# Attention's opening in halves with a new order of its first key copies; in the local blocks the last tile's roots, turns, scores and exponentials reordered

### What is the reference?

```python
# attention, 16 heads of 8
q = (x @ Wq.T + bq).reshape(b, s, 16, 8) * 8 ** -0.5      # k, v alike, unscaled
probs = softmax(einsum('bqhd,bkhd->bhqk', q, k))
out = einsum('bhqk,bkhd->bqhd', probs, v).reshape(b, s, 128) @ Wo.T + bo

# local block, twice: 8 heads of 64, windows of 64 tokens
q, k, v = split(shift_token(x) @ wqkv, 3)
q, k = rotary_xpos(l2norm(q) * qs, l2norm(k) * ksc)
x = x + local_attention(q, k, v) @ wo      # each window sees itself and the one before
h = layernorm(shift_token(x)) @ w1 + b1
a, g = split(h, 2)
x = x + (a * gelu(g)) @ w2 + b2
```

### What was edited?

In attention, normalising, turning, copying and projecting go by halves of two tiles; the selectors of groups 1 to 3 are placed later on ScalarE; and the keys of group 0 are spread as head 1 then 3 on ScalarE and head 0 then 2 on VectorE, the first scores waiting only for heads 0 and 1. In the local blocks the inverse roots of tile 3 move from GpSimd to VectorE, right after the tile's sum of squares. TensorE turns tile 3 and takes its scores ahead of the output turn of tile 0 and the probability turn of tile 2. ScalarE copies tile 3's q and k before the exponentials of tile 2, and leaves the copy of tile 2's turned probabilities to VectorE, whose own list is reordered.

```diff
@@ -113,20 +113,6 @@
         last.then_inc(done, 1)
     else:
         link(dve, c, last)
-
-
-def rsqrt_plain_steps(pool, c, v, y, t, done):
-
-    link(pool, c, pool.tensor_scalar(y.bitcast(I32), v.bitcast(I32), -0.5, float(MAGIC), ALU.mult, ALU.add))
-    for first, (scale, shift) in ((True, (1.0, -10.0 / 3.0)), (False, (-0.5, 1.5))):
-        link(pool, c, pool.tensor_tensor(t[0], y, y, ALU.mult))
-        link(pool, c, pool.tensor_tensor(t[0], t[0], v, ALU.mult))
-        link(pool, c, pool.tensor_scalar(t[1], t[0], scale, shift, ALU.mult, ALU.add))
-        if first:
-            link(pool, c, pool.tensor_tensor(t[1], t[1], t[0], ALU.mult))
-            link(pool, c, pool.tensor_scalar(t[1], t[1], 0.375, 5.0 * 0.375, ALU.mult, ALU.add))
-            link(pool, c, pool.tensor_tensor(y, y, t[1], ALU.mult))
-    pool.tensor_tensor(y, y, t[1], ALU.mult).then_inc(done, 1)
 
 
 def rsqrt_power(pool, m, ready, done, v, y):
...
@@ -273,7 +259,7 @@
     prob, osb = sb("prob", [P, 3, GH, S]), sb("osb", [P, 2, S])
     rec = sb("rec", [P, NT, GH])
     norm, norm_y, norm_next = (TokenNorm(nc, ctx, f"a_norm{n}", phase) for n in ("", "_y", "_next"))
-    WARM_NEXT = 6
+    WARM_NEXT, XT = 6, (OUT, SC + 3)
     tile = lambda t: slice(t * P, (t + 1) * P)
     half = lambda h: slice(h * HALF, (h + 1) * HALF)
     rows = lambda j, n: slice(QUAD * j, QUAD * j + n)
@@ -327,6 +313,8 @@
                     pe.wait_ge(s.act_served, group_item(g, 0) + 1)
                     pe.wait_ge(s.keys_spread, 2)
                 elif g < 2 and u == (g == 0):
+                    if g == 0:
+                        pe.wait_ge(s.keys_late, 1)
                     pe.wait_ge(s.act_served, group_item(g, 1) + 1)
                 elif u == 0:
                     pe.wait_ge(s.act_served, group_item(g, 0) + 1)
@@ -423,14 +411,17 @@
             keep_warm(m, pe, spare, 8)
             for t in range(NT):
                 pe.wait_ge(s.xn_done, t + 1)
-                last = pe.transpose(ps[:, OUT, tile(t)], xn[:, t, :], m.ident[:])
-            last.then_inc(s.x_turned, 1)
+                last = pe.transpose(ps[:, XT[t // 2], tile(t % 2)], xn[:, t, :], m.ident[:])
+                if t % 2:
+                    last.then_inc(s.x_turned, 1)
             keep_warm(m, pe, spare, 3)
             pe.wait_ge(m.loaded_early, 16 * m.loads_early)
             pe.wait_ge(s.scaled, 2)
-            pe.wait_ge(s.xn_copied, 1)
-            pe.matmul(ps[:, SC, :], wq_scaled[:], flat(xnT[:]), start=True, stop=True).then_inc(s.q_ready, 1)
-            pe.matmul(ps[:, SC + 1, :], m.wk[:], flat(xnT[:]), start=True, stop=True).then_inc(s.k_ready, 1)
+            for h in range(2):
+                pe.wait_ge(s.xn_copied, h + 1)
+                pair = flat(xnT[:, 2 * h:2 * h + 2, :])
+                pe.matmul(ps[:, SC, half(h)], wq_scaled[:], pair, start=True, stop=True).then_inc(s.q_ready, 1)
+                pe.matmul(ps[:, SC + 1, half(h)], m.wk[:], pair, start=True, stop=True).then_inc(s.k_ready, 1)
             pe.wait_ge(m.loaded, 16 * m.loads)
             for t in range(NT):
                 last = pe.matmul(ps[:, SC + 2, tile(t)], xnT[:, t, :], m.wv[:], start=True, stop=True)
@@ -504,9 +495,11 @@
                                    bias=m.ones_rows[:, 0:1]).then_inc(s.act_served, 1)
                     return
                 act.wait_ge(s.zeroed, g + 1)
-                for j in range(2 - 2 * g, GH):
+                for j in (1, 3) if g == 0 else range(GH):
                     own = rows(j, QUAD)
                     last = act.activation(kz[own, g, j, :], ps[own, bank, :], ACT.Identity, bias=m.ones_rows[own, 0:1])
+                    if g == 0 and j == 1:
+                        last.then_inc(s.keys_spread, 1)
                 last.then_inc(s.act_served, 1)
 
             def place_selectors(g):
@@ -536,18 +529,18 @@
             act.wait_ge(m.loaded_early, 16 * m.loads_early)
             act.activation(wq_scaled[:], m.wq[:], ACT.Copy, scale=HD0 ** -0.5).then_inc(s.scaled, 1)
             act.activation(bq_scaled[:], m.bq[:], ACT.Copy, scale=HD0 ** -0.5).then_inc(s.scaled, 1)
-            act.wait_ge(s.x_turned, 1)
-            act.activation(flat(xnT[:]), ps[:, OUT, :], ACT.Copy).then_inc(s.xn_copied, 1)
+            for h in range(2):
+                act.wait_ge(s.x_turned, h + 1)
+                act.activation(flat(xnT[:, 2 * h:2 * h + 2, :]), ps[:, XT[h], 0:HALF], ACT.Copy).then_inc(s.xn_copied, 1)
             act.wait_ge(m.loaded_sel, 16)
             act.wait_ge(s.sel_zeroed, 1)
-            for g in range(2):
-                place_selectors(g)
+            place_selectors(0)
             act.wait_ge(s.scaled, 2)
-            act.wait_ge(s.q_ready, 1)
+            act.wait_ge(s.q_ready, 2)
             act.activation(qh[:], ps[:, SC, :], ACT.Identity, bias=bq_scaled[:, 0:1]).then_inc(s.q_high, 1)
-            act.wait_ge(s.k_ready, 1)
+            act.wait_ge(s.k_ready, 2)
             act.activation(kh[:], ps[:, SC + 1, :], ACT.Identity, bias=m.bk[:, 0:1]).then_inc(s.k_high, 1)
-            place_selectors(2)
+            place_selectors(1)
             act.wait_ge(m.loaded, 16 * m.loads)
             copy_group_q(0)
             copy_group_k(0)
@@ -555,6 +548,7 @@
             act.wait_ge(s.set_pool, 2)
             act.activation(va[:, :, :, 0:HD0], ps[:, SC + 2, :].rearrange("p (t h d) -> p t h d", t=NT, d=HD0),
                            ACT.Copy).then_inc(s.v_copied, 1)
+            place_selectors(2)
             place_selectors(3)
             for n in range(SLOTS):
                 if n in Q_SLOT:
@@ -586,7 +580,8 @@
             pool.memset(va[:, :, :, HD0:HD0 + 1], 1.0).then_inc(s.set_pool, 1)
             pool.memset(kz[:, 0, :, :].bitcast(F32), 0.0).then_inc(s.zeroed, 1)
             pool.wait_ge(s.half_set, 1)
-            norm.invert(m, pool)
+            for h in range(2):
+                norm.invert_half(m, pool, h, h + 1)
             pool.wait_ge(s.xn_done, NT)
             for g in range(1, NGROUP):
                 pool.memset(kz[:, g, :, :].bitcast(F32), 0.0).then_inc(s.zeroed, 1)
@@ -647,10 +642,10 @@
 
             dve.memset(sel[:].bitcast(F32), 0.0).then_inc(s.sel_zeroed, 1)
             dve.wait_ge(m.loaded_x, 16)
-            norm.of(dve, chain, lambda t: x[:, t, :])
-            for t in range(NT):
-                dve.tensor_scalar(xn[:, t, :], x[:, t, :], norm.mean_var[:, t, 0:1], norm.root[:, t:t + 1],
-                                  ALU.subtract, ALU.mult).then_inc(s.xn_done, 1)
+            for h in range(2):
+                norm.stats_half(dve, chain, lambda t: x[:, t, :], h)
+            for h in range(2):
+                norm.normalise_half(dve, lambda t: x[:, t, :], xn, s.xn_done, h, h + 1)
             dve.wait_ge(s.q_high, 1)
             dve.scalar_tensor_tensor(out=ql[:], in0=ps[:, SC, :], scalar=bq_scaled[:, 0:1], in1=qh[:].bitcast(F32),
                                      op0=ALU.add, op1=ALU.subtract).then_inc(s.q_split, 1)
@@ -660,10 +655,10 @@
             dve.wait_ge(m.loaded, 16 * m.loads)
             dve.wait_ge(s.k_grouped, 1)
             dve.wait_ge(s.zeroed, 1)
-            for j in range(2):
+            for j, spread in ((0, s.keys_spread), (2, s.keys_late)):
                 own = rows(j, QUAD)
                 dve.tensor_scalar(kz[own, 0, j, :], ps[own, EX + group_item(0, 1) % 3, :], m.ones_rows[own, 0:1], None,
-                                  ALU.add).then_inc(s.keys_spread, 1)
+                                  ALU.add).then_inc(spread, 1)
             def add_folded():
                 dve.wait_ge(s.fold_bias_ready, 1)
                 for at in range(6 * L1):
@@ -750,7 +745,7 @@
         "h_done down_ready y_done next_ready x_done set_pool set_dve tables z_done bias_done "
         "exp_half turned_half copied_half p_copied_1 f_measured f_rooted "
         "late_copied")
-    chain, pool_chain = Count(phase.one("dve")), Count(phase.one("pool"))
+    chain = Count(phase.one("dve"))
     w, x, y = m.layer[l], m.x, m.y
     h_in, h_f, h_scaled, r_row = (sb(n, [P, S]) for n in ("h_in", "h_f", "h_scaled", "r_row"))
     rot, swap, sq = sb("rot", [P, NT, 2, INNER]), sb("swap", [P, 2, 2, INNER]), sb("sq", [P, 2, 2, INNER])
@@ -773,7 +768,6 @@
     SC = lambda t: 4 if t % 2 == 0 else 0
     scores = lambda t: ps[:, SC(t):SC(t) + 2, :].rearrange("p a (c k) -> p (a c) k", c=4)
     heads = lambda a: a.rearrange("p j (h d) -> p j h d", h=H1)
-    POOL_ROOTS = 3
 
 
     WARM_IN, WARM_DOWN, WARM_NEXT = 1, 8 if last_layer else 2, (4, 6)
@@ -896,13 +890,13 @@
                     pe.wait_ge(s.o_scaled, t)
                 if t == NT - 1:
                     pe.wait_ge(s.copied_half, 1)
-                elif t == 1:
-                    pe.wait_ge(s.p_copied_1, 1)
+                elif t:
+                    pe.wait_ge(s.p_copied_1, t)
                 else:
-                    pe.wait_ge(s.p_copied, t // 2 + 1)
+                    pe.wait_ge(s.p_copied, 1)
```

(29 more changed lines are left out.)

### What does the profiler show before the change?

The page is one execution under the profiler, slowest core; times in us unless marked ns, Lnnn a source line. Parts: engine busy times, 40 slices in busy tenths (PEclk is TensorE's granted clock), DMA queues, the critical chain, the costliest instruction groups (busy, mean ns, idle before and its releaser), DMA issues. The chain is left out here.

```text
span 306.2 us, 7297 instructions; the slowest of 8 cores (304.4 to 306.2 us)
## 1 busy us (share of the span) xinstructions
PE 263.0 (86%) x2846; PEld 204.6 (67%) x2846; DVE 207.6 (68%) x550; ACT 142.4 (47%) x297; POOL 103.9 (34%) x160
## 2 busy tenths in 40 slices
PE   5899999999968887799989877999898968767982
PEld 5667766667544455698854556988776967656972
DVE  5397767661068998776758987768749896323845
ACT  2878666666432647672626486724226304003030
POOL 6911546667022655303016453030322222001201
PEclk9999999999999888888888888888867567555799
DMA  4967576000000500000005000000000000000001
GB/s 116 202 207 217 109 180 190 2 1 2 2 0 1 120 2 2 1 3 0 2 1 120 2 1 2 2 0 2 2 0 2 2 0 5 4 5 2 0 0 34
DMA packets 11154, 11.85 MB, mean 39 GB/s; under 512 B 4976, under 2 KB 7920, under 8 KB 11120
## 3 DMA queue, kind: packets, MB, share of 16 engines
q1 hardware_dynamic: 10832, 11.13, 14.3%
q10 hardware_dynamic: 288, 0.26, 0.2%
HBM read 8.77 MB, written 0.26 MB: 29 GB/s over the span
## 5 line engine op out<-in xcount | busy, mean ns | idle before, releaser
L635 DVE TENSOR_REDUCE a_negm<-ps 128x2 f32<-128x1024 f32 x32 | 38.0, 1221 | 14.0 <-PE ps L338 13.7
L521 ACT ACTIVATE a_prob<-ps 128x512 f32<-128x512 f32 x64 | 34.1, 604 | 9.2 <-PE ps L360 9.2
L204 PE MATMUL ps<-ident 128*128 128x128 f32 x146 | 23.5, 321 | 6.9 <-DMA ident<-in_ident 3.6
L204 PEld LDWEIGHTS ps<-ident 128*128 128x128 f32 x146 | 22.2, 233 | 8.2 <-DMA ident<-in_ident 3.6
L360 PE MATMUL ps<-a_qx,a_kz 128*128 128x256 f32 x128 | 25.5, 305 | 2.0 <-ACT a_prob L521 1.5
L1079 ACT ACTIVATE b_prob<-ps,b_low_scaled,b_root 128x128 f32<-128x128 f32 x64 | 23.3, 483 | 6.1 <-DVE b_low_scaled L1235 6.1
L360 PEld LDWEIGHTS ps<-a_qx,a_kz 128*128 128x128 f32 x128 | 19.8, 189 | 7.0 <-ACT a_prob L521 4.1
L1159 POOL TENSOR_TENSOR b_rot<-b_rot,b_swap 128x1024 f32<-128x1024 f32 x8 | 18.9, 2362 | 15.0 <-DVE b_swap L1211 15.0
L338 PE MATMUL ps<-a_kz,a_qg 128*128 128x512 f32 x64 | 22.1, 426 | 0.5 <-DVE a_kz L665 0.4
L814 PE MATMUL ps<-b_wqkv,b_h_in 128*128 128x512 f32 x32 | 17.9, 687 | 1.5 <-DVE b_h_in L1324 1.0
L1557 PE MATMUL ps<-c_w_taps,c_xp 128*128 128x256 f32 (+1 forms) x64 | 17.4, 454 | 1.3 <-ACT c_xp L1844 1.3
(11 more groups left out here) (359 smaller groups left out, 645.8 us busy)
## 6 DMA issues: line engine op xcount, KB each, us to landing
b_past<-b_v SPq DMA_DIRECT2D x14, 128.0 KB, 2.4
b_wqkv<-in_b_wqkv SPq DMA_DIRECT2D x2, 768.0 KB, 7.4
c_w_taps<-in_c_taps SPq DMA_DIRECT2D x1, 768.0 KB, 5.1
b_w<-in_b_w SPq DMA_DIRECT2D x2, 341.0 KB, 8.2
b_wo<-in_b_wo SPq DMA_DIRECT2D x2, 256.0 KB, 8.1
b_direct<-in_b_direct SPq DMA_DIRECT2D x2, 256.0 KB, 4.9
b_swap<-in_b_swap SPq DMA_DIRECT2D x2, 256.0 KB, 4.9
a_kz<-a_kg SPq DMA_DIRECT2D x8, 64.0 KB, 2.0
```

The source lines that it names most:

```text
L204: pe.matmul(m.ps[:, bank, at:at + P], m.ident[:], m.ident[:], start=True, stop=True)
L521: act.activation(prob[:, q % 3, j, :], ps[:, EX + exp_item(e) % 3, :], ACT.Exp).then_inc(s.act_served, 1)
L635: dve.tensor_reduce(negm[:, g, qt, j:j + 2], ps[:, bank:bank + 2, :], AX.X, ALU.max, negate=True).then_inc(s.dve_served, 1)
```

### What were the times without the change?

| | value |
|---|---|
| time, median of 2 runs | 308.88 us (308.67 to 309.1) |
| profiled execution: time / span of its slowest core | 308.12 / 306.2 us |
| spans of all cores | 304.4 to 306.2 us |
| busy share of the span | PE 86%, DVE 68%, ACT 47%, POOL 34% |
| mean granted clock | 0.832 to 0.846 of full speed |
| local block 0 (95 to 152 us): PE, DVE, ACT, POOL busy | 50.82, 46.92, 33.27, 20.15 us; clock 0.83 |
| 115 to 138 us | 19.40, 18.79, 16.36, 8.03 us; clock 0.81 |
| 0 to 16 us | 11.45, 7.42, 8.76, 11.98 us; clock 1.00 |

### What did the forecast say?

The prediction took the touched stretches to be bound by chains of dependent short steps, not one engine's work. From 308.88 us it took 2.0 for the opening and 1.2 for two local blocks: 305.7, with clock 306.0 us, range 304.3 to 308.0.

### What happened to the run time?

The edit cost 1.4% of the run time.

The changed kernel takes 313.37 us (median of 7 runs) against 308.86 us for the kernel before; the ratio is 1.0142, 95% interval 1.0122 to 1.0163. The prediction was 306.0 us with a range of 304.3 to 308.0: slower instead of faster and far outside the range, though within 2% of the kernel before.

What follows compares the result with a forecast made beforehand.

Steps and rivals of the forecast that it cites:

- tile 3 be turned 2.5 us sooner: Local blocks: with VectorE doing nine root steps, the last turns start near 123.5 us, some 2.5 us earlier.
- each local block gains 0.6 us: Local blocks: the earlier weighing of the third tile leaves 0.6 us a block, 1.2 us in two.
- 2.0 us from the opening: Start of attention: halves and one key copy ahead of the first score save about 2.0 us, which carries through attention.
- About 1.9 us with gaps: Local blocks: VectorE's nine root steps of 0.17 us for the last tile take about 1.9 us with gaps.
- Stepping through the new orders: Local blocks, old durations: last maximum at 127.4 instead of 130.01 us, third tile's weighing at about 131.8 instead of 132.47.
- may give a little back: Local blocks: TensorE's granted clock, 0.81 to 0.83, may cost a little, so 305.7 becomes 306.0 us.
- Slack of 1.52 us before the last maximum: Local blocks: VectorE, given the roots and the third tile's probability copy, has 1.52 us of slack before the last maximum.
- the forecast 0.75: Start of attention: one key copy instead of two ahead of the first score saves 0.75 us.
- the halves: Start of attention: overlapping half copies, multiplications, roots and turns, with one selector copy off the way, save 1.2 us together.
- the selector copy of 0.63 us: Start of attention: one selector copy of 0.63 us comes off the way, part of the estimated 1.2 us.
- The rival, 310 us: Local blocks wait for VectorE, costing 1.5 us or more each, giving 310 us; slower by over 2% had chance 0.02.

### Why was the prediction wrong?

The prediction said that moving the last tile's inverse roots from GpSimd to VectorE lets tile 3 be turned 2.5 us sooner, that VectorE has slack for it, and that each local block gains 0.6 us; with 2.0 us from the opening that made 306.0 us. Measured were 313.37 us against 308.86, ratio 1.0142. That this is within 2%, as forecast with a chance of 0.93, is no merit of the working, in which no step led to a loss of this size.

**The main cause: the roots on VectorE stand ahead of the work that TensorE waits for.** With nothing but the roots moved to VectorE beside the new opening, the kernel took 312.61 us, where the new opening alone took 306.84 and the kernel before 308.21 on the same chip. These medians have no interval, but blocks compared at one clock level agree: on cores at 0.81 of full speed the two blocks together took 126.3 to 127.5 us with only the roots moved, 125.2 to 127.7 in the changed kernel and 121.5 to 122.7 in the kernel before. Nine small steps hold VectorE for 2.9 us just before it sums tile 0's denominators and takes tile 2's maxima. Everything behind comes later, and TensorE stands still for 2.7 us with the old order of turns, or 1.4 and 1.6 us with the new one. At the usual clock level of 0.81 a block took 62.5 to 62.6 us instead of 60.8 where the clock didn't fall.

Point by point:

- *"About 1.9 us with gaps" for the roots.* This is the term of the sum that failed. They took 2.9, since the first step, a 128x16 clamp, lasted 1.3 us. It waited until GpSimd's addition, two inputs in SBUF, was over, and with the roots put behind VectorE's next instruction it took 0.12 us. That exchange gave back 1.2 of the 1.8 us that block 1 had lost at full clock, and 1.2 of 2.1 in block 0. The Trainium skill's page "SBUF — State Buffer", section "SBUF: two separate sides", says that GpSimd and a VectorE instruction in a 2-port mode share one port pair under an exclusive lock, held for the whole instruction. By that rule a small step waits for the rest of a long addition. The trace agrees: the step ended within 0.04 us of the addition; which mode the step ran in, no run shows. The kernel before had the same wait in small. Tile 2's first step took 0.29 us there and ended at 114.49, when GpSimd's addition ended (112.11 + 2.36 = 114.47), where tile 0's, with no addition beside it, took 0.17:

```profile
112.11 2.36 POOL L1159 TENSOR_TENSOR b_rot<-b_rot,b_swap 128x1024 f32<-128x1024 f32 x1 [1.49 <-DVE b_swap L1211]
114.20 0.29 DVE L791 TENSOR_SCALAR b_sums<-b_sums 128x16 f32<-128x16 f32 x1
```

For tile 3 the prediction put the step near 119.75 us, when GpSimd's addition (118.78 + 2.37) had 1.4 us to go.

- *Stepping through the new orders, tile 2's weighing starts at 131.8 instead of 132.47 us.* It started at 134.48, in a block that began 0.97 us sooner, so 3.0 us later than before and 3.65 later than forecast. Beside the 1.15 us of the wait above, the step-through overlooked that the first output projection uses a bank which VectorE's copy of tile 2's probabilities must first free. It put the projection (1.33 us) ahead of that copy, but it ran behind it, after 1.6 us of idle TensorE. The rest is the clock. The three, 1.15, 1.33 and 1.28 us, make 3.76, near the 3.65. Set against the forecast's own gain of 0.67 us, the first two make a loss of 1.8 us a block, which is what the blocks without a fall lost. That is a working, not a test of the projection's place.
- *The clock "may give a little back".* Mis-sized. Idle time of 1.4 to 1.6 us was followed by a fall to 0.50 in the first block on five of the six cores at level 0.81; on core 6 tile 3's scores and tile 1's weighing then took 1.93 us each for 1.29, and a block with such a fall took 1.2 us longer than one without. With the 1.6 us gap ahead of tile 3's scores filled by eight small products, on another chip and at full clock, no core's clock fell in block 1, and the block took 58.67 us where the changed kernel's two cores at full clock had taken 59.75 and 60.06. The page "TensorE: Matmul & The Clock Gate", section "What's actually happening", of the Trainium skill has the array's clock gated down to 1.2 GHz after idleness; the trace agrees in kind, with 0.50 after 1.4 us of idle time.
- *Slack of 1.52 us before the last maximum takes VectorE's added work.* It did there: the last maximum started 0.84 us sooner in its block. But slack at one wait says nothing of the waits ahead of it: VectorE had none between tile 3's sum of squares and tile 2's maxima but 0.62 us.
- *2.0 us from the opening.* The mechanism held in part, the size not. On core 6 the first maximum came 1.1 us sooner and the first exponential 0.95 (24.26 against 25.21 us). There the key copy gave 0.67 of the forecast 0.75; the halves gave 0.44 of 1.2. The first half of k, 0.43 us on TensorE, went between the halves of q, and the selector copy of 0.63 us that the sum took off the way had not been in it, since ScalarE had finished it and still waited 0.18 us for q's product. Core 6 was also a lucky core: the mean start of the first exponential over eight cores was 24.82 to 25.29 us in the six profiles with the new opening and 25.47 and 25.60 in the two with the old one, so the opening gave about 0.4 us. The kernel with the opening alone was 1.4 us faster in the medians, without an interval, which is more than this start accounts for.
- *The rival, 310 us, by which VectorE is what the blocks wait for.* This is what happened, at 3 us a block with the clock's fall instead of 1.5. The prediction gave a result slower by over 2% a chance of 0.02 and left 310 us outside its range.

The account for core 6, the slowest in both profiles: the local blocks started 1.0 us sooner, and took 3.0 and 3.15 us longer, of which 1.8 us each are order and wait and the rest the clock's late fall. So block 1 ended 5.2 us later. The span was 4.7 us longer and the time 4.5; what gave back 0.5 us behind the blocks stays open. Of the 1.8 us, the wait for GpSimd is shown to be 1.2; the remaining 0.6 to 1.0 us a block fit the projection's later place by the working above, but no run took them apart. The changed kernel with the roots put back on GpSimd, and with tile 2's copy put back on ScalarE, was not tried.

### What carries over to other kernels?

A short chain moved to a faster engine is worth its release time minus its delay to everything behind it in that engine's list, so look at what that engine does next, not at its share of busy time or its slack further on. Before moving a small SBUF-to-SBUF step onto VectorE, see what GpSimd runs at that moment, and whether such steps already end together with its instructions: exchanging two neighbours was worth 1.2 us a block here. When halves of two products are interleaved, the first product's consumer waits for the second's half as well.

### What did the runs show of the hardware?

- A 128x16 VectorE clamp from SBUF to SBUF lasted 1.30 to 1.32 us beside GpSimd's addition and 0.12 us behind it, while a VectorE reduction of 1,024 columns out of SBUF beside the same addition took its usual 1.21 us.
- Clock levels differ between cores of one die: in one execution cores 0 and 1 had 0.97 over local block 0, and cores 2 and 3 had 0.81. On another chip all eight cores held 1.00 through most of both blocks with nearly the same work. Block 0 with the old orders takes 57.4 us at 1.00 and 60.6 to 60.8 at 0.81, a larger difference than this change makes in a block.
- A fall of the clock early in a block, at 116 us, cost nearly nothing at 0.81 (60.87 against 60.77 us, in block 1 61.07 against 60.75) and nothing at 1.00 (58.35 against 58.34 us, with the roots one place later); one late in the block cost 1.2 us. That waits of TensorE behind the early fall take it up is likely, but was not tested.
